# Set-up issued stage by stage, block-diagonal probabilities without exchanges, and a norm's scale and residual moved from GpSimd to VectorE, in a four-layer graph network

### What does this kernel compute?

```python
# x: [128, 64, 256], adj: [64, 64]; _gat_heads is masked attention with logits f1[i] + f2[j]
def _L0_gnn_ref(x, ...):
    h = elu(_gat_heads(x, adj, W_heads, a_heads))        # 4 heads, 256 -> 256 each
    h = h.transpose(0, 2, 1, 3).reshape(B, N, -1)        # 1024 features
    out = elu(_gat_heads(h, adj, W_out[None], a_out[None])[:, 0])
    y = relu(out @ w1 + b1) @ w2 + b2 + out
    return (y - mean(y)) / sqrt(var(y) + 1e-5) * ln_gamma + ln_beta
# _L1_gnn_ref: 8-head dot-product attention with q, k, v and output projections
# _L2_gnn_ref: deg * (x Wi + b) + adj @ (x Wj)
# _L3_gnn_ref: h = X @ W (256 -> 128), single-head attention, concat [alpha @ h, h]
x = _layernorm(x + _L0_gnn_ref(x, ...))
x = _layernorm(x + _L1_gnn_ref(x, ...))
x = _layernorm(x + _L2_gnn_ref(x, ...))
x = _layernorm(x + _L3_gnn_ref(x, ...))
```

### Which lines change?

Three things change. The set-up becomes a stage S of its own, with a semaphore for each set of weights; the passes ahead of the loop are merged into one order (HEAD) and those behind it into one (TAIL), and the loop's orders are other strings. The probabilities of the single-head attentions (B and D) are written twice side by side, transposed to 128 x 128 for each tile, and multiplied by the block-diagonal mask `same` on VectorE as they leave PSUM; one full matmul then serves both graphs of a tile, and the swapping DMAs and ScalarE's copies of the transposed probabilities go. In B, the scale by gamma and the residual, two GpSimd instructions, become two pairs of VectorE instructions that also hold the norm.

```diff
-def pipeline(eng, order, groups, x, a, b, c, d):
-    take(order, X=x(0, True))
-    take(order, X=x(1), A=a(0, True))
...
+def pipeline(eng, key, groups, setup, x, a, b, c, d):
+    end = groups - 1
+    take(HEAD[key], S=setup(), X=series(x(0, True), x(1), x(2), x(3)), A=series(a(0, True), a(1), a(2)),
+         B=series(b(0, True), b(1)), C=c(0, True))
     with eng.Fori(4, groups) as g:
-        take(order, X=x(g), A=a(g - 1), B=b(g - 2), C=c(g - 3), D=d(g - 4))
+        take(ORDER[key], X=x(g), A=a(g - 1), B=b(g - 2), C=c(g - 3), D=d(g - 4))
+    take(TAIL[key], A=a(end), B=series(b(end - 1), b(end)), C=series(c(end - 2), c(end - 1), c(end)),
+         D=series(d(end - 3), d(end - 2), d(end - 1), d(end)))
...
 # HEAD of two engines
+    "pe": "AAAAAAAAAAAAXAABABBBBABBBBAAXBABXAAAAAAAASBAACBBBCBABBCCAXBCACBBACBAAAACCAAACCAAC",
+    "dve": "SSAASXASAASAAAXAASAAAAABBSBABBAABBABSAASAABBAAABBABBBAAABAACBBBBBAABABACACBCCXAACBCCBAAABABABCAAABCCCACXBB",
...
 # VectorE's set-up, now in steps (S)
-            dve.wait_ge(raw_loaded, 16 * RAW0)
+                dve.wait_ge(raw_heads, 16)
+                dve.wait_ge(raw_att, 16)
+                dot_products(att_dots, [(raw_wh[:, h, c, :], raw_a[:, h, k, :], wa[:, c, k * H0 + h:k * H0 + h + 1])
+                                        for c in range(C) for h in range(H0) for k in range(2)], junk)
+                yield
+                dve.wait_ge(heads_rounded, 1)
+                ve.tensor_tensor(wh[1][:, :, :, :], raw_wh, wh[0][:, :, :, :].bitcast(F32),
+                                 ALU.subtract).then_inc(heads_set, 1)
+                yield
...
 # TensorE
-            pe.wait_ge(set_dve, 13)
-            pe.wait_ge(pool_set, 10)
             def heads(g, first=False):
+                if first:
+                    pe.wait_ge(pool_set, 10)
+                    pe.wait_ge(att_dots, 16)
...
+                if first:
+                    pe.wait_ge(heads_set, 1)
                 for u in (3, 4, 5, 6):
                     RA.evacuated(pe, g, u)
...
             def rest(g, first=False):
+                if first:
+                    pe.wait_ge(out_set, 2)
...
-                RB.filled(te.transpose(RB.bank(3)[:, 0:P], lg2.rearrange("p t n -> p (t n)"), ident32[:, :]), 3)
-                yield
-                pe.wait_ge(wh2_swapped, 32 * g + 32)
+                for t in range(T):
+                    last = te.transpose(RB.bank(3)[:, t * P:t * P + P], lg2d[:, t, :, :].rearrange("p d n -> p (d n)"), ident32[:, :])
+                RB.filled(last, 3)
+                yield
                 RB.evacuated(pe, g, 3)
...
                 for c in range(C):
-                    for s in range(2):
-                        for t in range(T):
-                            half = slice(t * NODES, t * NODES + NODES)
-                            w = wh2[half, t, c * P:c * P + P] if s == t else wh2x[half, c * P:c * P + P]
-                            k = c * P + s * NODES
-                            last = te.matmul(RB.bank(4 + t)[:, k:k + NODES], w, pt2[half, s * NODES:(s + 1) * NODES], start=True, stop=True)
+                    for t in range(T):
+                        k = c * G + t * P
+                        last = te.matmul(RB.bank(4)[:, k:k + P], wh2[:, t, c * P:c * P + P], pt2[:, t, :], start=True, stop=True)
...
 # VectorE, stage B
-                ve.tensor_tensor(lg2, lg2, bc(col(rden2[:, 0, :]), [P, T, NODES]), ALU.mult).then_inc(prob2_ready, 1)
+                for t in range(T):
+                    last = ve.tensor_scalar(lg2d[:, t, :, :], bc(lg2[:, t:t + 1, :], [P, 2, NODES]), rden2[:, 0, t:t + 1], None, ALU.mult)
...
+                RB.arrived(dve, g, 3)
+                RB.release(ve.tensor_tensor(pt2[:, :, :], RB.bank(3)[:, 0:T * P].rearrange("p (t n) -> p t n", t=T),
+                                           bc(same[:, :].bitcast(F32).rearrange("p (a n) -> p a n", a=1), [P, T, P]), ALU.mult), 3)
...
-                norm_apply(y0, z0, mv0, rs0, [ch.add, lambda i: i.then_inc(z_ready, 1)])
-                yield
-                dve.wait_ge(z_scaled, 2 * g + 2)
+                for t in range(T):
+                    ch.add(ve.scalar_tensor_tensor(z0[:, t, :], y0[:, t, :], mv0[:, t, 0:1], gamma_bc[:, :], ALU.subtract, ALU.mult))
+                yield
+                ch.wait()
+                dve.wait_ge(residual_ready, g + 1)
+                for t in range(T):
+                    ch.add(ve.scalar_tensor_tensor(z0[:, t, :], z0[:, t, :], rs0[:, t, 0:1], x_beta[:, t, :], ALU.mult, ALU.add))
+                yield
+                ch.wait()
...
 # ScalarE, stage B
-                RB.arrived(act, g, 3)
-                RB.release(sc_.activation(pt2[:, :], RB.bank(3)[:, 0:P], ACT.Copy), 3)
...
 # GpSimd, stage B
-                pool.wait_ge(z_ready, g + 1)
-                po.tensor_tensor(z0, z0, bc(gamma_bc[:, :].rearrange("p (a n) -> p a n", a=1), [P, T, D]),
-                                 ALU.mult).then_inc(z_scaled, 1)
-                yield
-                pool.wait_ge(z_scaled, 2 * g + 1)
-                pool.wait_ge(residual_ready, g + 1)
-                po.tensor_tensor(z0, z0, x_beta, ALU.add).then_inc(z_scaled, 1)
```

More of the change, by code:

```diff
@@ L56, in idle, with series @@
     yield from ()
-def pipeline(eng, order, groups, x, a, b, c, d):
-    take(order, X=x(0, True))
-    take(order, X=x(1), A=a(0, True))
-    take(order, X=x(2), A=a(1), B=b(0, True))
-    take(order, X=x(3), A=a(2), B=b(1), C=c(0, True))
-    with eng.Fori(4, groups) as g:
-        take(order, X=x(g), A=a(g - 1), B=b(g - 2), C=c(g - 3), D=d(g - 4))
[L67 to L70, removed]
+def series(*stages):
+    for n, stage in enumerate(stages):
+        if n:
+            yield
+        yield from stage
+def pipeline(eng, key, groups, setup, x, a, b, c, d):
+    end = groups - 1
+    take(HEAD[key], S=setup(), X=series(x(0, True), x(1), x(2), x(3)), A=series(a(0, True), a(1), a(2)),
+         B=series(b(0, True), b(1)), C=c(0, True))
+    with eng.Fori(4, groups) as g:
+        take(ORDER[key], X=x(g), A=a(g - 1), B=b(g - 2), C=c(g - 3), D=d(g - 4))
+    take(TAIL[key], A=a(end), B=series(b(end - 1), b(end)), C=series(c(end - 2), c(end - 1), c(end)),
+         D=series(d(end - 3), d(end - 2), d(end - 1), d(end)))
 class Banks:
@@ L236, in build_program @@
         rs2 = w32(T, 1)
-        held0, held1, held2 = w32(1), w32(1), w32(1)
         assert at[0] <= WORK, at
[L241 to L259, removed]
+        scratch = sb("scratch", [P, 344], F32)
+        wide = scratch[:, 0:128]
+        adj_i = scratch[:, 128:192].bitcast(I32)
+        adjt_i = scratch[:, 192:256].bitcast(I32)
+        adj_f = scratch[:, 256:320]
+        out_f = scratch[:, 320:336].rearrange("p (k n) -> p k n", k=H0 * C)
+        tmpc = scratch[:, 336:340]
         def rpair(name, shape):
@@ L280, in build_program @@
         xt1 = sb("xt1", [P, 2, C, G], F32R)
[L281 to L284, removed]
+        qkv = sb("qkv", [P, 4 * C * G], F32)
+        q32, k32, v32, v32x = (qkv[:, n * C * G:(n + 1) * C * G].rearrange("p (c n) -> p c n", c=C) for n in range(4))
         pt1 = sb("pt1", [P, T, HC * P], F32)
@@ L291, in build_program @@
         h3 = sb("h3", [P, T, D3 + 2], F32)
-        h3x = sb("h3_swapped", [P, D3], F32)
         dg3 = sb("diag3", [P, T, NODES], F32)
-        pt3 = sb("pt3", [P, P], F32)
+        pt3 = sb("pt3", [P, T, P], F32)
+        raw_wh = work[:, late:late + 2048].rearrange("p (h c n) -> p h c n", h=H0, c=C)
+        raw_wp = work[:, late:late + 2048].rearrange("p (k c n) -> p k c n", k=4, c=C)
+        raw_a = work[:, late + 2048:late + 4096].rearrange("p (h k n) -> p h k n", h=H0, k=2)
+        raw_wf = work[:, late + 2048:late + 3072].rearrange("p (k c n) -> p k c n", k=2, c=C)
+        raw_wm = work[:, late + 3072:late + 4096].rearrange("p (k c n) -> p k c n", k=2, c=C)
+        assert late + 4096 <= WORK
+        raw_wo = qkv[:, 0:2048].rearrange("p (k n) -> p k n", k=H0 * C)
+        raw_ao = xt3[:, :, :]
+        raw_a3 = h3[:, 0, 0:D3], h3[:, 1, 0:D3]
+        junk = [pt1[:, n // 2, n % 2 * D:n % 2 * D + D] for n in range(2 * T)]
         psum = ctx.enter_context(nc.psum_tensor("psum", [P, 8, 512], F32))
@@ L407, in _ @@
         def _(sp):
[L408 to L417, removed]
@@ L429, in _, with setup @@
-            sp.wait_ge(set_act, 9)
-            sp.wait_ge(set_dve, 6)
+            def setup():
+                sp.dma_start(raw_wh, io["w_heads"].rearrange("h (c p) n -> p h c n", p=P)).then_inc(raw_heads, 16)
+                yield
+                sp.dma_start(raw_a, io["a_heads"].rearrange("(a h) (k n) -> a h k n", a=1, k=2).broadcast_to([P, H0, 2, D])).then_inc(raw_att, 16)
+                yield
+                sp.dma_start(raw_wo, io["w_out"].rearrange("(k p) n -> p k n", p=P)).then_inc(raw_out, 16)
+                sp.dma_start(raw_ao, io["a_out"].rearrange("(a k n) -> a k n", a=1, k=2).broadcast_to([P, 2, D])).then_inc(raw_att2, 16)
+                yield
```

(86 more changed lines are left out.)

313 lines of the change are left out of this document (178 added, 135 removed).

### Where does the old version spend its time?

The page is one execution under the profiler, slowest core; times in us unless marked ns, Lnnn a source line. Parts: engine busy times, 40 slices in busy tenths (PEclk is TensorE's granted clock), DMA queues, the critical chain, the costliest instruction groups (busy, mean ns, idle before and its releaser), DMA issues. The chain is left out here.

```text
span 1490.2 us, 40013 instructions
## 1 busy us (share of the span) xinstructions
PE 1266.1 (85%) x13984; PEld 1159.7 (78%) x13984; DVE 1047.9 (70%) x2620; ACT 896.5 (60%) x2794; POOL 640.9 (43%) x571
## 2 busy tenths in 40 slices
PE   0168899999999999999999999999999999998864
PEld 0057788888888888888888888888888888887753
DVE  4324667777777877777777787777777777877553
ACT  1234466666666667766666666677666666666431
POOL 2023444444554554444445455444444554553320
PEclk9998799999999999999999999999999999999875
DMA  3210011111111111111111110111111111100000
GB/s 118 84 32 29 23 39 44 44 39 33 44 37 44 32 35 44 44 44 44 37 35 44 37 44 23 44 44 44 44 44 29 43 40 41 41 26 24 24 13 16
DMA packets 68957, 59.32 MB, mean 40 GB/s; under 512 B 6625, under 2 KB 68513, under 8 KB 68801
## 3 DMA queue, kind: packets, MB, share of 16 engines
q1 hardware_dynamic: 68432, 58.22, 13.5%
q0 software_dynamic: 496, 0.73, 0.2%
HBM read 40.05 MB, written 8.39 MB: 33 GB/s over the span
## 5 line engine op out<-in xcount | busy, mean ns | idle before, releaser
L520 POOL TENSOR_TENSOR heads_lo<-work,heads_hi 128x512 fp32r<-128x512 f32 x128 | 170.4, 1331 | 68.1 <-ACT heads_hi L661 66.3
L851 DVE TENSOR_SCALAR work<-work 128x256 f32<-128x256 f32 x320 | 167.5, 572 | 40.0 <-ACT work L669 38.7
L1073 PE MATMUL psum<-share,w_heads_hi 128*128 128x256 f32 x512 | 150.8, 295 | 5.2 <-DVE share L899 4.0
L667 ACT ACTIVATE work<-work,eps 128x2 f32<-128x2 f32 x160 | 46.9, 293 | 177.9 <-DVE work L842 175.1
L1073 PE MATMUL psum<-w_out_hi,heads_hi 128*128 128x258 f32 x512 | 151.1, 295 | 0.9 <-DVE work L951 0.9
L1075 PE MATMUL psum<-share,w_heads_lo 128*128 128x256 f32 x512 | 145.6, 284 | 0.0
L1074 PE MATMUL psum<-share,w_heads_hi 128*128 128x256 f32 x512 | 145.3, 284 | 0.0
L1074 PE MATMUL psum<-w_out_lo,heads_hi 128*128 128x258 f32 x512 | 145.0, 283 | 0.0
L1075 PE MATMUL psum<-w_out_hi,heads_lo 128*128 128x258 f32 x512 | 144.5, 282 | 0.0
L567 POOL TENSOR_TENSOR diag<-work,eye 128x128 f32<-128x128 f32 x32 | 12.8, 399 | 287.2 <-ACT work L765 287.2
L837 DVE BATCH_NORM_STATS2 work<-work 128x6 f32<-128x256 f32 x320 | 118.9, 414 | 13.2 <-POOL work L546 11.9
(11 more groups left out here) (216 smaller groups left out, 4724.2 us busy)
## 6 DMA issues: line engine op xcount, KB each, us to landing
work<-x_dram SPq DMA_DIRECT2D x64, 256.0 KB, 2.8
work<-xT_dram SPq DMA_DIRECT2D x32, 256.0 KB, 2.9
x_swapped<-x_dram SPq DMA_DIRECT2D x64, 128.0 KB, 3.1
out_dram<-work SPq DMA_DIRECT2D x32, 256.0 KB, 2.2
wh_swapped<-wh SPq DMA_DIRECT2D x64, 64.0 KB, 2.0
v32x<-v SPq DMA_DIRECT2D x64, 64.0 KB, 2.1
h_swapped<-h SPq DMA_DIRECT2D x64, 32.0 KB, 1.8
work<-w_heads_dram SPq DMA_DIRECT2D x1, 1024.0 KB, 5.7
```

The source lines that it names most:

```text
L520: po.tensor_tensor(ht[1][:, C * h:C * h + C, :], hf[h % 2], ht[0][:, C * h:C * h + C, :].bitcast(F32), ALU.subtract).then_inc(ht_lo, 1)
L667: sc_.activation(rs[:, :, 0], mv[:, :, 1], ACT.Ln, bias=eps[:, 0:1]).then_inc(safe, 1)
L851: add[t](ve.tensor_scalar(dst[:, t, :], src[:, t, :], mv[:, t, 0:1], rs[:, t, 0:1], ALU.subtract, ALU.mult))
L1073: te.matmul(out, lhs[0], rhs[0], start=start, stop=False)
```

### How long did it take before?

| Of the kernel before | |
|---|---|
| median of 3 runs | 1490.27 us |
| profiled execution, its own time | 1492.89 us |
| its span in the trace | 1490.2 us |
| mean granted TensorE clock | 0.965 |
| TensorE (PE) busy | 1266.1 us, 85% |
| VectorE (DVE) busy | 1047.9 us, 70% |
| ScalarE (ACT) busy | 896.5 us, 60% |
| GpSimd (POOL) busy | 640.9 us, 43% |

### What happened to the run time?

The changed kernel takes 1374.77 us (median of 4 runs, 1373.76 to 1375.94), the kernel before 1489.98 us in the same session.

A forecast was written before the change was run, and what follows sets the result against it. TensorE was taken to bound the loop, and loads, dot products and weight splits the set-up. Gains of 32 us (set-up), 10 (draining), 4 (filling) and 17 (loop) sum to 63 us, giving 1427 us, range 1395 to 1455, 8 times in 10.

The forecast's parts named there:

- Set-up and filling: Ahead of the loop: TensorE starts at about 22 us instead of about 65; 32 us net, plus 4 for filling.
- the filling: The passes ahead of the loop, merged into one order: a gain of 4 us.
- give-back: Ahead of the loop: output's dot products and 2.3 us subtractions in VectorE's queue among the first groups' work cost 8 us.
- Draining: Behind the loop: the merged order closes some of TensorE's gaps, 10 us; the last group's own chain stays.
- The loop: In the loop: TensorE's wait for the swapped operand goes, masks stand on its path; 0.6 us a group, 17 us.
- That TensorE's work stays equal and VectorE gains 2 us a pass: In the loop: TensorE's work about equal; VectorE gains 2 us a group, to 33 of 40, still under TensorE.
- The way to the slower side: In the loop: VectorE's added 2 us a group reach TensorE, losing 56 us, about 1506 us; chance of slower 0.05.

### Why was the prediction wrong?

The direction was right, the size was not: 63 us forecast, 115 us measured (1489.98 to 1374.77 us).

- **Set-up and filling: 36 us forecast, 42.9 us measured.** The step was that TensorE could start at about 22 us instead of 65, counted as 40 us though the difference is 43, less 8 us given back, plus 4 us for the filling. TensorE started at 18.2 us instead of 62.8, 44.6 us earlier. The first of the GpSimd instructions that open stage A in each group (`diag`, 128x512) came 44.7 us earlier and the fourth, in the loop's first pass, 42.9 us earlier, so give-back and filling together took 1.8 us, where 4 were forecast. The mechanism held; the start was under-sized and the give-back over-sized.
- **Draining: 10 us forecast, 14.8 us measured.** The busy share of TensorE at the very end hardly changed (13.8 of 33 us after, 12.3 of 31 before), as forecast.
- **The loop: 17 us forecast, 59.5 us measured. This is the term that failed.** It was sized by one wait, TensorE's 0.8 us a pass for the swapped operand, less a little for the masks, and it put the new order of the steps in the loop at nothing, without a reason. It also put at nothing how VectorE's and GpSimd's instructions meet. A pass fell from 41.16 to 38.95 us in the mean, while TensorE's own work fell by 0.4 us.
- **That TensorE's work stays equal and VectorE gains 2 us a pass** was right (38.1 to 37.7 us and 31.8 to 34.1 us).
- **The way to the slower side**, VectorE's added work reaching TensorE, is real in the old order: there the block-diagonal attentions alone took 1503.2 us and the norm on VectorE alone 1521.8 us, against 1489.3 us before. So the removed exchange, on which the forecast of the loop rested, was no gain by itself. Of the 1506 us named for this way, the 40 us gained outside the loop should have been 46 by the forecast's own terms (36 and 10).

**The main cause of the measured outcome is the new order of the steps in the loop.** The changed kernel with an adaptation of the old order in its loop, and everything else kept, took 1480.3 us: 105.5 us of the gain went, some 18 us of them by a VectorE stall in 15 passes that came with that order. The new order alone, put on the kernel before with the old operations, took 1453.5 us against 1490.5 us, with a pass of 39.90 instead of 41.16 us: 34 of the loop's 59.5 us. It is an order in which TensorE no longer waits for the low part of stage C's attention output (VectorE), stage D's `diag` (GpSimd) and the swapped operand (55 us in 20 passes together before), though the swapping DMAs are still there. In the changed kernel one wait of 1.0 us a pass and one of 0.2 us are left.

**The other 0.95 us a pass, 26 us in 27 passes, go, as far as these runs show, with a stall that the norm's move takes away.** With the order alone, a VectorE TENSOR_SCALAR of 0.42 us lasts 1.52 us in each pass, beside the GpSimd instruction that adds the residual, and that instruction is one of the two that the change takes off GpSimd. With the new order and the block-diagonal attentions, the move of the norm took a pass from 41.99 to 41.02 us and the kernel from 1509.0 to 1476.9 us. The new order with the norm's move and without the block-diagonal attentions was not run. Those gave the loop nothing that the runs can show: with the new order they took a pass from 39.90 to 41.99 us, by two more stalls.

**The second cause is the set-up by stage with the merged filling and draining.** The kernel before with both parts (the block-diagonal attentions and the norm on VectorE), the new order of the loop and one stalling pair of instructions replaced had a pass of 39.00 us, as good as the changed kernel's 38.95, and took 1421.2 us. The 46.4 us to 1374.8 us lie outside the loop, but for 1.3 us (27 passes of 0.05 us): 34.0 us ahead of it and 9.1 us behind it in the traces. The rest of the 42.9 and 14.8 us, 8.9 and 5.7 us, that kernel had already, with the old set-up and the old filling and draining orders.

**A third thing decides 2.0 us a pass, and no reading of the diff shows it.** With the same operations in the same order but the old set-up and filling, a pass took 41.02 us and the kernel 1476.9 us. In each pass the second of a pair of VectorE TENSOR_SCALARs (0.28 us) lasted 1.31 us, as long as a GpSimd instruction that began 0.10 us after the pair, and a later one (0.42 us) lasted 1.40 us. The second of the pair begins 0.20 us after the first. In the changed kernel GpSimd begins 0.21 us after the pair, just behind it, and neither is stretched. With the pair written as TENSOR_TENSORs, both stalls went and the kernel fell by 55.8 us. The Trainium skill ("SBUF — State Buffer", "Who interferes with whom") has VectorE and GpSimd share a pair of ports that one of them holds for a whole instruction; the rows of the TENSOR_SCALARs agree with that, those of the TENSOR_TENSORs don't, as the second of that pair began behind GpSimd too (0.11 us) and took 0.28 us. There the measurement decides. What makes the engines meet 0.1 us earlier or later was not settled. It isn't the 12-byte shift of the tiles (1376.2 us without it in the changed kernel, 1483.6 us with it in the slower one). The way in which the loop is entered, or other addresses, are left, and neither was run. As far as the runs show, it is luck that the changed kernel falls on the good side of these 0.1 us.

### What carries over to other kernels?

Where engines are in-order queues and the busiest is at 93%, a new order of the steps is itself a change, and perhaps the largest: list the bottleneck's waits in one pass of the loop, and ask of each whether the diff's new order, not only its new operations, can close it. A part that frees one wait and loads an engine at 78% can lose in the old order and be harmless or a gain in a new one, so try parts and order together, and look for stalls before you call a part bad: the block-diagonal attentions alone lost 13.9 us, and 15 of its 27 passes, all without the stall of 2.17 us, took 41.1 to 41.2 us against 41.0 us before. When two kernels with the same instructions in the same order differ, compare the mean duration of one instruction, form by form: a mean of 796 ns beside 281 ns names the stall. The changed kernel isn't free of them: its 128x256 TENSOR_SCALARs take 745 ns in the mean (0.41 us in the median; 581 ns in the mean before), 63 of 166 of them over 0.56 us. What these cost was not tried.

### What did the runs show that was not expected?

- A TENSOR_SCALAR (in the kernel before with both parts and the new order of the loop) and a TENSOR_TENSOR in its place, of the same shape (128x128, 281 and 282 ns alone), behaved differently beside the same GpSimd TENSOR_TENSOR at the same distance (0.10 and 0.11 us): the second of the TENSOR_SCALAR pair took 1.31 us, while the TENSOR_TENSOR pair took 0.48 us together and GpSimd's instruction 1.54 us instead of 1.32.
- Single passes in which TensorE's clock drops. With the norm on VectorE alone, 10 of the 27 passes took 43.2 to 43.3 us instead of 41.7; the kernel before has one such pass (42.66 us), the changed kernel none. Stretches of 2 us in one of them (TensorE busy, granted clock, DMA share, GB/s):

```profile
661.45:663.45 2.00, 2.00 (x50) 1.00 0.28 66
663.45:665.45 2.00, 1.20 (x39) 1.00 0.27 66
665.45:667.45 2.00, 2.00 (x24) 0.82 0.00 0
667.45:669.45 2.00, 2.00 (x18) 0.50 0.00 0
669.45:671.45 2.00, 1.64 (x12) 0.83 0.00 0
671.45:673.45 2.00, 1.60 (x13) 1.00 0.14 33
```

  The granted clock falls from 1.00 to 0.50 (from 2.4 to 1.2 GHz) behind a stretch in which TensorE was busy for 1.20 of 2.00 us, and the pass is 1.6 us longer. The pass just before it has the same 1.2 us stretch at 1.00 throughout, so the same waits sometimes cost the clock as well. In that kernel the drops make 10 x 1.6 = 16 us, about half of its loss; the rest is its base pass, 41.67 against 41.05 us (TensorE's new wait of 0.6 us for `xt`, the low part of the transposed rows, which VectorE makes).
